# Turning the normalised x tiles by transposing DMA, in a fused attention and gated-mixture kernel

## The diff under test

TensorE no longer turns the tiles and ScalarE no longer copies them. ScalarE applies the scaling and the shift to a whole tile in place of VectorE, and the SyncE queue issues one transposing DMA per tile, from its buffer straight into `xnt`. Each transposing DMA waits for the one before it to have landed. VectorE starts the statistics of a tile only after ScalarE has scaled the tile before. A buffer is loaded again once its transposing DMA has landed.

```diff
@@ gpsimd
             for t in range(2, NT):
-                e.wait_ge(s_tr, 4 * (t - 1))
+                e.wait_ge(s_tr, 16 * (t - 1))
                 e.dma_start(out=xs[t % 2], in_=xb[128 * t:128 * t + 128, :]).then_inc(s_x[t % 2], 16)
@@ sync
+            for t in range(NT):
+                e.wait_ge(s_xn, t + 1)
+                if t >= 1:
+                    e.wait_ge(s_tr, 16 * t)
+                e.dma_start_transpose(out=xn4[:, t // 4, :, 128 * (t % 4):128 * (t % 4) + 128], in_=xs[t % 2]).then_inc(s_tr, 16)
@@ vector
                 e.wait_ge(s_x[t % 2], 16 * (t // 2 + 1))
+                if t >= 1:
+                    e.wait_ge(s_xn, t)
                 for i in range(8):
                     e.bn_stats(bst[:, 6 * i:6 * i + 6], x[:, 512 * i:512 * i + 512])
...
-                e.tensor_scalar(nmr, mv[:, 0:1], rsd, -1.0, ALU.mult, ALU.mult)
-                e.drain()
-                e.tensor_scalar(x, x, rsd, nmr, ALU.mult, ALU.add).then_inc(s_xn, 1)
+                e.tensor_scalar(nmr, mv[:, 0:1], rsd, -1.0, ALU.mult, ALU.mult).then_inc(s_nm, 1)
@@ scalar
                 e.activation(sdv, mv[:, 1:2], AF.Sqrt, bias=c_eps[:], scale=1.0).then_inc(s_sd, 1)
-                tb, c0 = t // 4, 128 * (t % 4)
-                for i in range(4):
-                    e.wait_ge(s_tr, t * 4 + i + 1)
-                    e.copy(xn4[:, tb, 8 * i:8 * i + 8, c0:c0 + 128],
-                           bank[i][:].bitcast(BF16).rearrange("p (fc c) -> p fc c", c=128)).then_inc(s_tev, 1)
+                e.wait_ge(s_nm, t + 1)
+                e.activation(xs[t % 2], xs[t % 2], AF.Identity, bias=nmr, scale=rsd).then_inc(s_xn, 1)
@@ tensor
-            def turn(t):
-                if t == 0:
-                    e.wait_ge(s_id, 16)
-                e.wait_ge(s_xn, t + 1)
-                for i in range(4):
-                    if t >= 1:
-                        e.wait_ge(s_tev, 4 * (t - 1) + i + 1)
-                    pt = bank[i][:].bitcast(BF16)
-                    for j in range(8):
-                        fc = 8 * i + j
-                        mm = e.transpose(pt[:, 128 * j:128 * j + 128], xs[t % 2][:, 128 * fc:128 * fc + 128], c_id[:])
-                    mm.then_inc(s_tr, 1)
...
             def value(t):
-                e.wait_ge(s_tev, 4 * t + 4)
+                e.wait_ge(s_tr, 16 * (t + 1))
...
-            turn(0)
             for t in range(NT):
-                if t + 1 < NT:
-                    turn(t + 1)
                 value(t)
```

More of the change, by code:

```diff
@@ L193, in build_nc @@
         s_bb = [sem("s_bb0"), sem("s_bb1")]
-        s_tr, s_v, s_lg, s_fill, s_s, s_av = sem("s_tr"), sem("s_v"), sem("s_lg"), sem("s_fill"), sem("s_s"), sem("s_av")
+        s_tr = sem("s_tr")
+        s_v, s_lg, s_fill, s_s, s_av = sem("s_v"), sem("s_lg"), sem("s_fill"), sem("s_s"), sem("s_av")
         s_nrm, s_htr = sem("s_nrm"), sem("s_htr")
         s_fev = [sem("s_fev0"), sem("s_fev1")]
-        s_sd, s_tev, s_exp, s_sq, s_t, s_hwT = sem("s_sd"), sem("s_tev"), sem("s_exp"), sem("s_sq"), sem("s_t"), sem("s_hwT")
-        s_ini, s_var, s_xn, s_vadd, s_lev, s_hw = sem("s_ini"), sem("s_var"), sem("s_xn"), sem("s_vadd"), sem("s_lev"), sem("s_hw")
+        s_sd, s_xn, s_exp, s_sq, s_t, s_hwT = sem("s_sd"), sem("s_xn"), sem("s_exp"), sem("s_sq"), sem("s_t"), sem("s_hwT")
+        s_ini, s_var, s_nm, s_vadd, s_lev, s_hw = sem("s_ini"), sem("s_var"), sem("s_nm"), sem("s_vadd"), sem("s_lev"), sem("s_hw")
         s_rope, s_nmax, s_bq, s_y, s_avf, s_res = sem("s_rope"), sem("s_nmax"), sem("s_bq"), sem("s_y"), sem("s_avf"), sem("s_res")
@@ L568, in _ @@
                         e.wait_ge(s_rope, ROPE_Q[(h, b)] + 1)
-                    if n < 3:
-                        e.wait_ge(s_tev, 4 * NT)
-                    else:
+                    if n >= 3:
                         e.wait_ge(s_exp, n - 2)
```

## What the kernel has to compute

```python
xn = _layernorm(x, axis=-1)                     # x: (4, 2048, 4096), f32
# attention: 32 query heads, 8 key/value heads, D = 128
xq = (xn @ wq + bq).reshape(B, S, H, D)
xk = (xn @ wk + bk).reshape(B, S, KV, D)
xv = (xn @ wv + bv).reshape(B, S, KV, D)
q, k = _rope(xq, cos, sin), _rope(xk, cos, sin)
s = softmax(q @ k.T / sqrt(D)) @ v              # each k, v head serves four query heads
# gate: a linear layer plus 8 experts of rank 16, mixed by sparsemax
base_out = einsum('bsd,od->bso', xn, W_base) + b_base
weights = sparsemax(einsum('bsd,ed->bse', xn, W_router) + b_router)
h = einsum('bsd,edr->bser', xn, lora_A)
g = silu(base_out + einsum('bser,bse,ero->bso', h, weights, lora_B))
out = x + s * g
```

## Where the time went without the edit

| What | Value |
|---|---|
| Time before, median of three runs | 1765.83 us (1762.19 to 1889.3) |
| Profiled execution, its own time | 1766.91 us |
| Its span, slowest core | 1765.3 us (cores 1747.3 to 1765.3) |
| Busy: TensorE / VectorE / ScalarE | 1705.8 / 572.5 / 894.5 us |
| Chain that ended last: TensorE / DMA | 94% / 3% of the span |
| Of that chain, turning blocks (L496) | 2% |
| Granted TensorE clock, mean of the core | 0.974 |

### One profiled run, no edit

How to read it: one execution, slowest core, us unless ns; L and a number is a source line. 1 busy time by engine, 2 the same in 40 slices (tenths; PEclk the granted TensorE clock), 3 DMA queues, 4 the chain that set the end, 5 groups by cost and what they waited for, 6 DMA issues and landing times.

```text
span 1765.3 us, 45531 instructions; the slowest of 8 cores (1747.3 to 1765.3 us)
## 1 busy us (share of the span) xinstructions
PE 1705.8 (97%) x17760; PEld 1192.5 (68%) x17760; DVE 572.5 (32%) x1437; ACT 894.5 (51%) x1332; POOL 85.0 (5%) x192
## 2 busy tenths in 40 slices
PE   3689999999999999999999999999999999999998
PEld 2345484868568686767586868585686767677777
DVE  3567526222232323231322222222313232323232
ACT  2234302454455656554455555544555565655566
POOL 1000000000000000000000000000000000000000
PEclk9888889999999999999999999999999999999999
DMA  9765251122232222221222222222222222222200
GB/s 152 116 99 96 48 90 25 39 50 46 46 61 52 56 50 52 51 56 38 49 52 50 52 50 52 50 52 52 58 48 56 52 51 50 52 50 51 50 31 32
DMA packets 30158, 99.90 MB, mean 57 GB/s; under 512 B 3840, under 2 KB 5888, under 8 KB 22656
## 3 DMA queue, kind: packets, MB, share of 16 engines
q0 software_dynamic: 8640, 62.10, 21.9%
q1 hardware_dynamic: 21312, 34.89, 6.1%
HBM read 142.29 MB, written 16.78 MB: 90 GB/s over the span
## 4 chain that ended last, share of the span: by engine, by line
PE 94%; DMA 3%; DVE 1%; issue 1%; ACT 0%; DVEq 0%; ACTq 0%; POOLq 0%
PE pb L545 31%; PE pb L541 27%; PE pb L557 13%; PE pb L573 12%; PE pb L506 6%; DMA ar<-xb 3%; PE pb L519 2%; PE pb L496 2%; PE pb L584 1%; DVE ar L285 1%; DVE ar L293 0%; ACT ar L453 0%; DVEq L286 0%; ACT L437 0%; DVE ar L287 0%
## 5 line engine op out<-in xcount | busy, mean ns | idle before, releaser
L453 ACT ACTIVATE ar<-pb,cneg 128x512 bf16<-128x512 f32 x1024 | 702.3, 687 | 620.4 <-PE pb L573 610.4
L545 PE MATMUL pb<-xnt,ar 128*128 128x512 bf16 x2560 | 639.5, 380 | 0.0
L541 PE MATMUL pb<-ar,xnt 128*128 128x128 bf16 x8192 | 551.0, 219 | 0.1
L541 PEld LDWEIGHTS pb<-ar,xnt 128*128 128x128 bf16 x8192 | 505.8, 98 | 57.3
L545 PEld LDWEIGHTS pb<-xnt,ar 128*128 128x128 bf16 x2560 | 250.2, 98 | 247.7 <-issue 6.0
L573 PE MATMUL pb<-ar 128*128 128x512 bf16 x1024 | 388.1, 379 | 0.0
L557 PE MATMUL pb<-vt,ar 128*128 128x129 bf16 x4096 | 379.2, 220 | 1.6 <-ACT ar L453 1.6
L557 PEld LDWEIGHTS pb<-vt,ar 128*128 128x128 bf16 x4096 | 288.5, 98 | 112.9 <-issue 2.3
L506 PE MATMUL pb<-ar,xnt 128*128 128x512 bf16 x512 | 134.6, 429 | 6.5 <-DMA ar<-wvp 6.5
L392 DVE TENSOR_REDUCE qmx<-pb 128x1 f32<-128x512 f32 x64 | 44.2, 691 | 231.4 <-PE pb L584 231.4
L506 PEld LDWEIGHTS pb<-ar,xnt 128*128 128x128 bf16 x512 | 54.4, 108 | 79.1 <-issue 64.7
(11 more groups left out here) (64 smaller groups left out, 660.3 us busy)
## 6 DMA issues: line engine op xcount, KB each, us to landing
ar<-wblk POOLq DMA_DIRECT2D x36, 1056.0 KB, 11.1
ar<-xb POOLq DMA_DIRECT2D x16, 1024.0 KB, 10.1
ar<-xr SPq DMA_DIRECT2D x64, 256.0 KB, 2.6
out<-ar SPq DMA_DIRECT2D x64, 256.0 KB, 2.8
ar<-wvp POOLq DMA_DIRECT2D x4, 1024.0 KB, 33.3
ar<-law POOLq DMA_DIRECT2D x1, 1088.0 KB, 17.8
ar<-bbr SPq DMA_DIRECT2D x16, 64.0 KB, 8.2
ar<-cosf POOLq DMA_DIRECT2D x1, 512.0 KB, 15.1
```

The costliest lines, as they stand in the source:

```text
L453: e.activation(exps[n % 4], bank[n % 3][:], AF.Exp, bias=cneg[:, u % 8:u % 8 + 1], scale=RSC).then_inc(s_exp, 1)
L541: mm = e.matmul(ps[:, 128 * (j // 33):128 * (j // 33) + 128], tile_of(t)[:, fc, :] if fc < 32 else hwT[:, 128 * t:128 * t + 128], wt[:, 12 ...
L545: mm = e.matmul(ps[:], wt[:, 128 * j:128 * j + 128], xn4[:, b, j, :], start=j == 0, stop=j == 31)
```

## Timing with the edit

The edit cost 3.7% of the run time.

The changed kernel is slower: the ratio to the kernel before is 1.0374, with a 95% interval of 1.0332 to 1.0416; 1.037 times 1765.83 us is 66 us more. (The medians of that comparison, 1835.01 and 1822.97 us, take in disturbed executions, which the ratio leaves out.) In a later comparison it took 1844.23 us beside a kernel before of 1767.12 us: 77 us more by these medians, and some 90 us by the ratio of 1.0516 (1.0397 to 1.0635).

A forecast was written before the change was run, and what follows sets the result against it. The prediction took the way round two buffers, 15 us per tile against 10.5, to bound the opening stage; it would end at 277 us, 53 us later, with up to 7 us regained by the clock: 1825 us, range 1780 to 1940.

The forecast's parts named there:

- A longer opening stage moves the end by as much: First 224 us: later TensorE work starts when the last tile's value matmuls end; predicted 277 us against 223.9, 53 us more.
- A transposing DMA priced by the nearest row, 10.1 us, that of a load: Way round a buffer: no row prices the transposing DMA, so it takes a same-size 1024 KB tile load, 10.1 us.
- The load of tile 5 "about 10 us later", landing near 100 us: Opening stage: this load, started at 75.3 us before the change, starts about 10 us later and lands near 100 us.
- Two buffers give 15 us per tile: Opening stage: load, statistics, scaling, transposing DMA and handoffs take 30 us round a buffer; two buffers give 15, against 10.5.
- have to carry both: DMA engines, 0.55 busy in the steady stretch before the change, must carry both loads and transposing DMAs.
- the sum: Opening stage: tile 5 lands near 100 us, ten tiles end at 250, the last one's work takes 27: 277 us.
- The clock gives back up to 7 us: Router matmuls after the opening stage: TensorE, less pressed, may regain up to 7 of 35.7 us by a fuller clock.
- The way to no loss, a transposing DMA of 5 us and a pace of 11 us: Strongest no-loss case: transposing DMA lands in about 5 us, statistics and scaling set the pace, fuller clock pays; about 1765 us.
- the serial passage of statistics and scaling: Opening stage, no-loss case: statistics then scaling of each tile, about 11 us a tile, alone sets the pace.
- the ten tiles after it: Opening stage after tile 5's load lands near 100 us: ten more tiles at 15 us end at 250 us.

## Afterwards

### Why the time was foreseen and the way to it was not

The prediction was 1825 us, 1780 to 1940, with 0.78 on slower: the kernel was slower by 3.7% (66 us), so direction and size held. The main cause is as it said in kind: the transposing DMA adds a pass of every tile through the DMA engines ahead of the value matmuls, and the opening stage, 82 us longer in the profiled execution, moves the end. With that pass as a plain copy the kernel took 1808.6 us, 41 us above the kernel before; with the scaling moved to ScalarE but the turning left on TensorE it took 1774.8, 8 us above. On top comes what was not foreseen: where a load starts within half a microsecond after a transposing DMA, both crawl, mostly at 13 to 90 GB/s, and take 28 to 31 us. With the first transposing DMAs held until the next load had landed, and nothing else altered, the kernel took 1811.4 us, and the changed kernel 1844.2, each beside a kernel before of 1767 us, on two chips: some 33 of 77 us are the crawls, 44 the rest. (In the first comparison the changed kernel took 1822 to 1844 us, so there the crawls would be 11 to 32 us.) On the second chip alone, a kernel that holds the first transposing DMAs back and scales on VectorE took 1807.5, 37 us less than the changed one.

Point by point:

- **"A longer opening stage moves the end by as much"**: right. The last value matmuls end 82 us later in the profiled execution, the router matmuls give 4 back, and the span is 77 us longer.
- **A transposing DMA priced by the nearest row, 10.1 us, that of a load**: the term that was mis-sized. Undisturbed it lands in 6.7 us. Behind queued loads or ahead of one it takes 15.7 to 31 us. No single price fits; what stands beside it decides.
- **The load of tile 5 "about 10 us later", landing near 100 us**: wrong. It went out 40 us later, at 115.7 us, and landed at 145. Of this, 22 us came from the first transposing DMA: issued at 24 us, it landed at 47.6, since value weights were queued ahead of it and the engines carried mostly these until 43 us; until the change TensorE turned the first tiles in that time without any DMA. A crawl of 31 us came next: with the first transposing DMAs held until the next load had landed, the load of tile 5 went out at 104.3 us, 11 us earlier. A second crawl, on this core, made the load of tile 5 itself last 29 us and delayed that of tile 6.
- **"Two buffers give 15 us per tile"**: the figure was near (13.6 measured, 10.5 before), its mechanism was not. With the first transposing DMAs held back and the scaling back on VectorE, the way round a buffer lost 2.4 us, so that two buffers would give 12 us per tile, and the loads still went out 13.1 us apart (13.2 without that step). The traces show load and transposing DMA one after the other on the DMA engines: a load of 8 to 9 us, then about 4 us in which the transposing DMA, issued long before, gets through at 290 GB/s, then 0.5 us to the next issue. Of the load's time the first 2 us move no bytes. That this alternation alone sets the pace is read from the traces; no run shortened the transfers themselves. The sentence that the DMA engines "have to carry both" named the limit, and the sum did not use it.
- **The clock gives back up to 7 us**: 3.8 us in the profiled execution, 5.4 in the kernel that holds the first transposing DMAs back (30.3 us of router matmuls for 35.7).
- **The way to no loss, a transposing DMA of 5 us and a pace of 11 us**: undisturbed it is close to that, 6.7 us, but the pace is 13.6 us and not 11: a tile's load and a transposing DMA follow each other on the DMA engines, which the serial passage of statistics and scaling leaves out. With that passage alone, TensorE turning, the loads went out 11.1 us apart and the kernel took 1774.8 us.

The sum let the opening stage end at 277 us; in the profiled execution it ended at 306. The load of tile 5 went out 30 us later than in the sum and, crawling, took 14 us longer; the ten tiles after it cost 15 us less than forecast. That the total came out near is in part luck: errors of this size lean against each other, and the forecast holds no crawl.

### What to carry to other kernels

Moving work from a busy engine to the DMA engines is priced by what is queued there when it is issued, and by the order of issue, not by its time alone. Look first at the stretches where the queues are full of weights, and check whether the load that a landing releases goes out together with the next transposing DMA. If it does, letting the load land first is cheap: here it took 33 us off in the later comparison.

### What the hardware showed that was not expected

- A transposing DMA of 1 MB by itself moved at 200 to 230 GB/s and landed in 6.7 us; released from behind a load, it ended at up to 293 GB/s. The Trainium skill, "Advanced Engine Details and Errata", section "X-Bar Transpose (TRN2)", expects 350 to 400 GB/s; no transposing DMA here reached that. Whether the output's layout, blocks of 128 columns that lie apart, has a part in it, no run shows.
- A transposing DMA and a load that starts just after it slow each other to 13 to 90 GB/s for most of the time; with the load issued 4 us ahead, they do not. The Trainium skill, "DMA: Bandwidth & Descriptors", section "Rules for kernel authors", says, in a row on transposes that corrupt each other, that a transpose next to ordinary DMAs needs nothing. Of time that row says nothing; in this trace the transposing DMA took 31 us against 6.7. What in the engines causes it stays open; a plain copy of the same pieces did not show it.
- A stream of small pieces beside a queue of large ones gets little of the bytes: from 24 to 43 us, 706 small packets of the transposing DMA, 0.18 MB, went beside 386 large ones (1151 - 765), 3.16 MB. The same page, section "Queues, rings and completion order", says that an engine takes turns between its queues packet by packet; the trace agrees in kind, at nearly two small packets to a large one.
